# Mixing and routed experts in one block, with sixteen expert tiles beside the last groups

## What was changed

The two blocks become one. Each expert's rows lie in the order of the groups, so a tile of 256 rows that ends before the row counter had after group 10 (`PLAN_A`) can run before groups 11 to 15 are placed. A first plan lists sixteen (`EARLY`) such full tiles while the pipeline still runs; a second one lists the other 55 in the order of the group in which they end, last groups first (`LEVELS`). The mixing pipeline stops after step 18, and what is left of groups 13 to 15 (norms, router, best two, placing, shares, scatter) is spread over the slots of the tiles. One PSUM bank holds a turned tile and one an output, instead of two each. Results come back in nine pieces, seven of which need fewer than 71 tiles; they are loaded, added and stored between the later tiles.

```diff
+LEVELS = (2, 6, 10, 13)
+PLAN_A = LEVELS[2]
+EARLY = 16
+SEGS_A, SEGS = 3, len(LEVELS) + 1
...
-    LAST = 6
+    LAST = 3
...
+    TURN, OUTS = ring.TURN, 5
+    FIRST, SECOND = 1, 2
+    SLOTS = NT + SECOND
+    def full(g):
+        return (g + 1) * GT * TOP // E_SLOTS - (ER * (E_SLOTS - 1)) // E_SLOTS
+    def done_from(g):
+        rest = EARLY + NT - full(max(g - 1, PLAN_A))
+        return rest if g > PLAN_A else max(rest, NT - (full(g - 1) if g > 0 else 0))
+    PARTS_BACK = [(first, n, done_from(max(b + 1 for b in (-1, *LEVELS) if (b + 1) * TPG <= first)))
+                  for first, n in ((56, 8), (48, 8), (40, 8), (32, 8), (28, 4), (20, 8), (12, 8), (4, 8), (0, 4))]
+    LOAD_AT = (44, 56, 59, 62, 65)
+    STORE_AT = (50, 60, 63, 66, 69)
+    ADD_AT = (46, 57, 60, 63, 66, 71, 72)
...
+        XT, XY = PT0[:, 0:E_SLOTS], PT1[:, 0:E_SLOTS]
...
         @block.sync
+            def load(j):
+                weights = ring.weights(sp, routed, tile_expert, j)
+                place = ring.rows(sp, sorted_rows, tile_row, j)
+                if j >= TURN:
+                    sp.wait_ge(tgt, j - TURN + 1)
+                    sp.wait_ge(y_out, j - TURN + 1)
+                sp.dma_start(ring.place(j), place).then_inc(loaded[j % TURN], 16)
+                sp.dma_start(We[:, j % TURN, :], weights).then_inc(loaded[j % TURN], 16)
+            def load_results(c):
+                first, n, needs = PARTS_BACK[c]
+                all_returned(needs)
+                if c >= len(Y):
+                    sp.wait_ge(added, c - len(Y) + 1)
...
+            sp.wait_ge(listed, 2)
...
+            all_scattered(sp, PLAN_A)
+            for j in range(EARLY):
+                load(j)
+            sp.wait_ge(planned, ROWS_B)
             firsts = [sp.value_load(headi[0:1, e:e + 1], min_val=0, max_val=ER * CAP - E_SLOTS) for e in range(ER)]
             sp.wait_ge(pad_set, 2)
             for row in firsts:
                 sp.dma_start(sorted_rows[bass.ds(row, E_SLOTS), :].rearrange("(n p) c -> p n c", p=P), empty[:, :, :])\
                     .then_inc(pads_in, 16)
...
+            sp.wait_ge(listed, 4)
             sp.wait_ge(pads_in, 16 * ER)
+            all_scattered(sp, GROUPS - 1)
+            for j in range(EARLY, NT):
+                load(j)
+                if j in LOAD_AT:
+                    load_results(LOAD_AT.index(j))
+                if j in STORE_AT:
+                    store(STORE_AT.index(j))
+            for c in (5, 6):
+                load_results(c)
+            for c in (5, 6):
+                store(c)
+            for c in (7, 8):
+                load_results(c)
+            for c in (7, 8):
+                store(c)
...
         @block.gpsimd
+            for g in range(GROUPS - 2):
+                scatter(g, range(SHARE))
+            for s in range(SLOTS):
+                for m in range((s - 3) * 2, (s - 2) * 2):
+                    if 0 <= m < 2 * SHARE:
+                        scatter(GROUPS - 2 + m // SHARE, range(m % SHARE, m % SHARE + 1))
+                if tile(s - SECOND):
+                    results_back(s - SECOND)
...
         @block.scalar
+            for s in range(SLOTS):
+                if tile(s - FIRST):
+                    expert_gelus(s - FIRST)
+                if s == 0:
+                    turned(g - 1, zt_full, PO, ZT, zt_out, lg_full, 1)
+                    copy(g - 1)
+                    shares(g - 2)
+                    act.wait_ge(scales, GROUPS + 4)
+                    act.wait_ge(scattered[g % ZBUFS], scattered_by(g - ZBUFS))
+                    apply(2, g + 4, ZX[:, g % ZBUFS, 0, :, 0:C], zn)
+                if s == 2:
+                    turned(g, zt_full, PO, ZT, zt_out, lg_full, 1)
+                    copy(g)
+                    shares(g - 1)
+                if s == 4:
+                    shares(g)
...
         @block.vector
+                if k == PLAN_A + 6:
+                    rows_of_first()
+                if k == PLAN_A + 7:
+                    find_tiles(0, EARLY, PT0, SEGS_A, VA)
+            g = GROUPS - 1
+            places(g - 2)
+            rwkv_residual(g)
+            norm_stats(2, g)
+            rsqrts(g + 4)
...
+            for s in range(SLOTS):
+                if tile(s):
+                    expert_turned(s)
+                if s == 1:
+                    best_two(g - 1)
+                if s == 2:
+                    places(g - 1)
+                if s == 3:
+                    best_two(g)
+                if s == 4:
+                    places(g)
+                if tile(s - SECOND):
+                    targets(s - SECOND)
+                    results_out(s - SECOND)
+                if s == 5:
+                    rows_of_rest()
+                if s == 6:
+                    find_tiles(1, NT - EARLY, PO, SEGS, VB)
+                if s == 7:
+                    list_tiles(1, NT - EARLY, PO, SEGS, 3)
+                if s in ADD_AT:
+                    add_results(ADD_AT.index(s))
...
         @block.tensor
+            for s in range(SLOTS):
+                if s == 0:
+                    route_turn(g - 1)
+                    pe.wait_ge(listed, 2)
+                if tile(s):
+                    expert_turn(s)
+                if s == 1:
+                    router(g - 1)
+                    pe.wait_ge(gated, 2 * GROUPS)
+                    pe.wait_ge(yt_out, GROUPS)
+                if s == 3:
+                    router(g)
+                if s == 6:
+                    pe.wait_ge(zt_out, GROUPS)
+                    spread_plan(1, NT - EARLY, PO, VB, VB.shape[1])
+                if tile(s - FIRST):
+                    expert_first(s - FIRST)
+                if s == 2:
+                    ranks(g - 1)
+                    route_turn(g)
+                if s == 4:
+                    ranks(g)
+                if s == 7:
+                    turn_lists(1, NT - EARLY, PO)
+                if s == EARLY + SECOND:
+                    pe.wait_ge(listed, 4)
+                if tile(s - SECOND):
+                    expert_second(s - SECOND)
```

More of the change, by code:

```diff
@@ L896, in mixers @@
         SI = sb("SI", [P, ZBUFS, TOP, TPG], U32)
[L899 to L903, removed]
+        headi, start, bias_start = sb("headi", [1, ER], U32), sb("start", [1, ER]), sb("bias_start", [1, 2, ER])
+        HD, T = sb("HD", [1, SEGS, ER]), sb("T", [1, SEGS + 1, ER])
+        full_i, N = sb("full_i", [1, SEGS, ER], I32), sb("N", [1, SEGS, ER])
+        one, excl, off = sb("one", [1, SEGS_A * ER]), sb("excl", [1, SEGS_A, ER]), sb("off", [1, SEGS, ER])
+        endsA, offA = sb("endsA", [1, SEGS_A * ER]), sb("offA", [1, SEGS_A, ER])
+        moved = sb("moved", [1, 1])
+        VA, VB = sb("VA", [1, 2 * SEGS_A * ER + 2]), sb("VB", [1, 2 * SEGS * ER + 2])
+        step_e = sb("step_e", [P, SEGS, ER])
+        ji, jc, j256 = sb("ji", [P, 1], I32), sb("jc", [P, 1]), sb("j256", [P, 1])
+        reached, prod, found_at = sb("reached", [P, SEGS * ER]), sb("prod", [P, 2, SEGS * ER]), sb("found_at", [P, 2])
+        IT = sb("IT", [P, OUTS, SUB], U32)
+        GT_ = sb("GXT", [P, 2, E_SLOTS])
+        HG = W0[:, :, :, :].rearrange("p a b w -> p (a b w)")[:, 0:2 * HT_N * E_SLOTS].rearrange(
+            "p (a n r) -> p a n r", a=2, n=HT_N)
+        YB = sb("YB", [P, SUB, C])
+        YS = sb("YS", [P, OUTS, SUB, C])
+        results = chip.dram("results", [2 * TOKENS, C], F32)
         PT0, PT1, PO, PM = (chip.ps(ctx, n, [P, GT]) for n in ("bpt0", "bpt1", "bpo", "bpm"))
@@ L907, in mixers @@
         PVG = [chip.ps(ctx, f"bpvg{n}", [P, 2, 2, C]) for n in range(2)]
+        XT, XY = PT0[:, 0:E_SLOTS], PT1[:, 0:E_SLOTS]
+        XH = [bank[:, 0:E_SLOTS] for bank in PH] + [
+            bank[:, :, :, :].rearrange("p a b c -> p (a b c)")[:, 0:E_SLOTS] for bank in PVG]
         def sem(name):
@@ L950, in scattered_by, with all_scattered, tile, landed @@
             return 16 * TPG * TOP * (g // ZBUFS + 1)
+        def all_scattered(eng, last):
+            for n in range(ZBUFS):
+                eng.wait_ge(scattered[n], scattered_by(last - (last - n) % ZBUFS))
+        def tile(j):
+            return 0 <= j < NT
+        def landed(j):
+            return 32 * (j // TURN + 1)
         block = ctx.enter_context(nc.Block())
@@ L991, in _, with all_returned, store @@
                 experts(g)
-            sp.wait_ge(plan_made, 2)
+            def load(j):
[6 more added lines that the diff above has]
+                sp.dma_start(We[:, j % TURN, :], weights).then_inc(loaded[j % TURN], 16)
+            def all_returned(tiles):
+                for i in range(OUTS):
+                    sp.wait_ge(returned[i], SUB * 16 * ((tiles - 1 - i) // OUTS + 1))
+            def load_results(c):
[3 more added lines that the diff above has]
+                    sp.wait_ge(added, c - len(Y) + 1)
+                for k in range(TOP):
+                    sp.dma_start(Y[c % len(Y)][:, k, 0:n * C], results.rearrange("(k p t) c -> p k (t c)", k=TOP, p=P)[
```

(190 more changed lines are left out.)

215 lines of the change are left out of this document (51 added, 164 removed).

## What the kernel has to compute

```python
x = x + attention(layernorm(x))
x = x + picked_ffn(layernorm(x))        # one of 8 small networks for each sequence
x = x + rwkv_mix(layernorm(x))          # decaying sum over the sequence, gates, values
x = x + experts(layernorm(x))

def experts(x):                         # E = 8 experts, hidden H = 512, top K = 2
    logits = _ln(x, router_ln_scale, router_ln_bias) @ router_w.T + router_b
    topw, topi = top_k(softmax(logits), 2)
    gates[t, topi] = topw / sum(topw)
    y_e = gelu(_ln(x, ls_e, lb_e) @ w1_e.T + b1_e) @ w2_e.T + b2_e
    return sum over e of gates[:, e] * y_e
```

## Baseline

| what | us |
|---|---|
| median of 3 runs | 1116.32 |
| the profiled execution, its time | 1114.44 |
| its span | 1112.7 |
| TensorE busy (PE) | 931.5 (84%) |
| VectorE busy (DVE) | 723.3 (65%) |
| ScalarE busy (ACT) | 656.0 (59%) |
| GpSimd busy (POOL) | 514.3 (46%) |

### Its profile

One profiled execution on the slowest core, in us unless ns is written; L12 is line 12 of the kernel. 1 busy time (PEld: TensorE's weight loads), 2 busy tenths in 40 slices (PEclk: granted clock), 3 DMA queues, 4 the chain that ended last, 5 costly groups with the idle time before them and its releaser, 6 DMA issues. The chain is left out here.

```text
span 1112.7 us, 24696 instructions
## 1 busy us (share of the span) xinstructions
PE 931.5 (84%) x7903; PEld 661.9 (59%) x7903; DVE 723.3 (65%) x2090; ACT 656.0 (59%) x1433; POOL 514.3 (46%) x802
## 2 busy tenths in 40 slices
PE   2799999999999999458998889954099999999950
PEld 0244444544444444257787778843099999999940
DVE  6788889899999885134588888885223333333326
ACT  2178888888888888323687878842044444444410
POOL 5665666556666520000005555556345555555540
PEclk9799999999999999856899998876599999999985
DMA  7322222222222220271112222111534444444439
GB/s 202 78 60 61 61 64 78 71 70 80 61 61 61 61 61 4 54 210 57 38 43 77 78 79 78 59 39 48 146 122 157 156 160 157 162 153 163 155 115 367
DMA packets 90491, 111.50 MB, mean 100 GB/s; under 512 B 13476, under 2 KB 67866, under 8 KB 90304
## 3 DMA queue, kind: packets, MB, share of 16 engines
q1 hardware_dynamic: 81296, 92.61, 27.2%
q0 software_dynamic: 8640, 16.93, 4.8%
q10 hardware_dynamic: 432, 0.39, 0.1%
HBM read 29.65 MB, written 23.09 MB: 47 GB/s over the span
## 5 line engine op out<-in xcount | busy, mean ns | idle before, releaser
L576 DVE TENSOR_REDUCE attn_NM<-attn_smax 128x2 f32<-128x512 f32 x512 | 325.5, 682 | 44.1 <-PE attn_smax L706 41.8
L501 ACT ACTIVATE attn_PR<-attn_score 128x512 f32<-128x512 f32 x512 | 278.3, 599 | 58.9 <-PE attn_score L722 55.8
L1736 ACT ACTIVATE moe_HG<-moe_xph,attn_L 128x256 f32<-128x256 f32 x284 | 121.5, 473 | 167.7 <-PE moe_xph L1758 167.7
L1047 POOL DMA_INDIRECT sorted_rows<-mix_ZX,mix_SI x128 | 125.9, 984 | 199.2 <-issue 150.5
L1684 POOL DMA_INDIRECT results<-moe_YS,moe_IT x142 | 139.5, 983 | 146.3 <-DVE moe_IT L1702 122.1
L706 PE MATMUL attn_smax<-attn_KP,attn_QP 64*128 64x256 bf16 x1024 | 170.8, 279 | 15.2 <-DMA attn_KP<-attn_edge 12.6
L722 PE MATMUL attn_score<-attn_QP,attn_KP 64*128 64x256 bf16 x1024 | 165.3, 273 | 11.5 <-DVE attn_NM L576 8.7
L1709 DVE TENSOR_TENSOR moe_YB<-moe_xpy,attn_L 128x256 f32<-128x256 f32 x71 | 30.1, 424 | 172.1 <-PE moe_xpy L1768 172.1
L1768 PEld LDWEIGHTS moe_xpy<-attn_W2T,moe_HG 128*128 128x128 f32 x1136 | 137.8, 192 | 3.6
L754 PE MATMUL attn_pv<-attn_PR,attn_V 128*32 128x256 f32 x2048 | 136.8, 385 | 2.6 <-ACT attn_PVS L509 2.0
L722 PEld LDWEIGHTS attn_score<-attn_QP,attn_KP 64*128 64x128 bf16 x1024 | 70.8, 94 | 114.5 <-ACT attn_PR L501 82.5
(11 more groups left out here) (272 smaller groups left out, 1496.3 us busy)
## 6 DMA issues: line engine op xcount, KB each, us to landing
attn_L<-attn_WX SPq DMA_DIRECT2D x71, 322.0 KB, 2.7
attn_QP<-attn_S SPq DMA_DIRECT2D x96, 128.0 KB
attn_KP<-attn_S SPq DMA_DIRECT2D x93, 128.0 KB
attn_W2raw<-sorted_rows SPq DMA_DIRECT2D x71, 130.0 KB, 2.1
mix_W<-attn_L SPq DMA_DIRECT2D x32, 257.0 KB
moe_Y<-results SPq DMA_DIRECT2D x16, 512.0 KB, 7.6
attn_w_raw<-in_L_ffn_w SPq DMA_DIRECT2D x16, 256.0 KB, 6.3
out<-X SPq DMA_DIRECT2D x8, 512.0 KB, 8.2
```

The costliest lines, as they stand in the source:

```text
L501: nc.scalar.activation(PR[:, n % PRB, :], SC[n % SCB][:, :], ACT.Exp).then_inc(exp_out, 1)
L576: nc.vector.tensor_reduce(NM[:, k % NMB, :, h ^ 1], PM[n % SCB][:, :].rearrange("p (t m) -> p t m", t=TPB), AX.X, ALU.max, negate=True).th ...
L1047: nc.gpsimd.indirect_dma_start(out=sorted_rows, out_offset=bass.IndirectOffsetOnAxis(ap=SI[:, g % ZBUFS, n, i:i + 1], axis=0), in_=ZX[:, g ...
L1736: nc.scalar.activation(HG[:, j % 2, n, :], PH[n][:, :], ACT.Gelu, bias=We[:, j % TURN, H + n:H + n + 1])\
```

## On the chip

The edit saved 2.8% of the run time.

The changed kernel takes 1083.38 us (median of 4 runs, 1082.09 to 1087.02) against 1116.22 us: a ratio of 0.9715, 95% interval 0.9688 to 0.9741. The profiled execution of after spans 1082.3 us against 1112.7, so the traces have 30.4 us to explain.

A forecast was written before the change was run, and what follows sets the result against it. TensorE was taken to bound the kernel during the tiles, after a hole of waiting. From 1116 us, 36 gained at the start and 21 at the end, less 18 and 6 given back, made 1083 us, range 1062 to 1104.

The forecast's parts named there:

- the end: After the last product: seven of nine result pieces no longer wait for the last tile; 20 instead of 41.3 us, 21 gained.
- the start: Hole before the first tiles: sixteen tiles fill it, first products at about 768 instead of 804 us, 36 us gained.
- The sum: Whole kernel: 1116 - 36 + 18 + 6 - 21 = 1083 us.
- the early slots: First eight tile slots: placing two groups and a second plan in VectorE's queue cost 18 us over the tile pace.
- the pads: SyncE between loads 15 and 16: reading eight heads and writing pads takes about 9.7 us, partly hidden; 6 us lost.
- TensorE bounds the tiles: Tile stretch, 804.4 to 1071.4 us: TensorE busy 266.88 of 267.00 us for 71 tiles, about 3.76 us each.
- one buffer instead of two: Tile stretch: a single product buffer should not slow the pace, since turn and first product cover VectorE; no size given.
- TensorE is busy up to the last group's router: Stretch before the tiles: the mixing block keeps TensorE busy until the router of the last group; no size given.
- the early plan: Before the first product: some 10 us added for this plan on VectorE, the last norms and the first load.
- The strongest way to slower: VectorE's and SyncE's in-order queues stall TensorE in sixteen early tiles and at results' loads: over 60 us, about 1125; slower 0.06.

## Looking back

### Why the prediction was right, and which of its terms were off

- The measured 1083.4 us has two causes. By the traces the larger is the end: most results are loaded, added and stored beside later tiles, and the stretch behind the last product fell from 41.3 to 19.5 us, 21.8 us. With the results put back behind the last tile, and nothing else changed, that stretch was 40.6 us again and the kernel took 1103.5 us. The smaller is the start: the first product comes 32.8 us earlier, but the tiles then need 24.2 us more, so 8.6 us stay. The kernel with the start alone is 11 us shorter than before by its span and 16 by its ratio of 0.9857; by ratios the end is worth 16 us too, so which part is larger rests on the traces.
- The sum gained 33 us (36 at the start, less 18 in the early slots and 6 at the pads, and 21 at the end); the traces gained 30.4, the medians 32.8. The mechanism was right, but two of its terms were far off and happened to cancel, as the points below show: that 1083 was met so closely is in part luck.
- That TensorE bounds the tiles at 3.73 to 3.76 us each and that one buffer instead of two would not slow them was right: seven tiles of after take 26.12 us with TensorE busy for all of it. Only at the last tile does the single output buffer show, with one wait of 0.7 us. That TensorE is busy up to the last group's router is not what the kernel before shows: from 720 to 760 us it works 27.03 of 40 us. No term hung on it.
- The start was put 36 us earlier, from 804 to 768 us. 804 was the first turn of a tile, though; the old first product came at 805.6, and the new one at 772.8: 4.8 us later than forecast. 3.7 us of this were there before any of the change's steps in this stage, behind a set-up at a lower granted clock (0.56 against 0.62); in four other kernels with the same set-up it was 0.8 to 5.1 us. The rest was nearly met: of some 10 us allowed for the early plan, the last norms and the first loads, the early plan took 3.0 and the way from the router's turn of group 14 to the first product 8.4.
- The loss in the early slots was put at 18 us and is 10.1. VectorE's chains for routing fit mostly beside TensorE's 3.7 us and cost 2.5; what holds TensorE is the second plan, for whose last step it waits 3.91 us at one place, with slower products behind it. With no tile beside the groups, the first product came 16.2 us later and the kernel took 1092.9 us: the overlap is worth 6 to 10 us, not 16.
- The pads were put at 6 us and cost 12.1. The sum took 9.7 us of reading and issuing and let the five-deep ring hide a part; it left out that SyncE also waits 4.4 us for the pads to land, and the low clock behind the stop. Written one behind each of eight loads, they let tile 16 start 4.54 us after tile 15 instead of 14.06, and the kernel took 1072.5 us, 10.8 us less by medians. This term was mis-sized by about as much as that of the early slots, with the opposite sign (6 too low, 8 too high), so the sum came out right by compensation.
- The end was put at 21 us and is 21.8: this term was read almost exactly from the trace of before. Loads and additions beside the tiles, which the sum left out, cost about 1 us: from tile 17 on the tiles take 208.97 us with them and 207.95 without.
- The strongest way to slower, stalls in all sixteen tiles and again at the loads of results, did not come: tiles 8 to 15 run at the full pace, and SyncE's queue stops TensorE only once, at the pads.
- The stop at tile 16 costs more than its wait. TensorE had done nothing for 10.17 us; then a turn took 0.69 us instead of 0.38 and tile 17 came 1.8 us late, at a granted clock of 0.74 over that stretch against 1.00 before and after: part of it ran at 1.2 GHz, the rest at 2.4. The Trainium skill states in "TensorE: Matmul & The Clock Gate", Part 1: "the default state is throttled, and activity releases the throttle". The trace agrees: the slow turn stands right behind the idle stretch, and by tile 17 a turn takes 0.38 us again.

### What to carry to other kernels

When work is overlapped at both ends of a stage, cost each end from its own stretch, and count the new work that is put into the in-order queues beside the filled hole: here the start gained 32.8 us and gave 24.2 back, the end kept its 21.8. A batch of small reads and transfers that once stood in an idle stretch becomes a stop when it lands between the loads of a ring; spread over the loads (one pad behind each of eight) it nearly disappears. An experiment that "undoes one part" must be read in its own trace, since what it leaves in place can make it worse than the old kernel: with the groups, the second plan and the pads put back in front of the first tile, the first turn came 3.3 us later than in the kernel before and the tiles took 6.0 us more. And a time at which a stage begins can be late for reasons in front of it, so compare it at an earlier step too before it is put down to the change: here 3.7 us were there at group 0.

### What was not expected of the hardware

Between a load and the first pad 5.7 us pass in which SyncE reads eight values into registers, 0.7 us each, more than issuing the eight pads, 4.35 us. With one pad behind each of eight loads, 0.75 to 1.1 us lay between a load and its pad in seven of the eight, with one read in between. Two loads of 512 KB of results and two additions of 1.2 us for each full piece, beside the tiles, hardly slowed TensorE: from tile 17 on it is busy 208.00 of 208.97 us while the DMA queues move 192 GB/s, against 148 in the kernel before.
